# The last stage of edge attention: the norm is applied by ScalarE, a low part is made by GpSimd, and TensorE gets products that nobody reads

### What does this kernel compute?

```python
attn = ex / denom[src]
Vt = Xv[:, dst].transpose(1, 0, 2, 3)
Y = jax.ops.segment_sum(attn[..., None] * Vt, src, num_segments=n)
Y = Y.transpose(1, 0, 2, 3).reshape(bt, n, d)
return Y @ W_out.T
...
x = _layernorm(x + _L2_gnn_ref(...), axis=-1)     # (x - m) / sqrt(v + eps)
x = _layernorm(x + _L3_gnn_ref(x, L3_gnn_W, adj), axis=-1)
```

### Which lines change?

Applying the norm, `(sum - mean) * rstd`, becomes on VectorE a small operation `shift = -mean * rstd` for the four row groups, and on ScalarE four activations `sum * rstd + shift`. The low part of the weighted values goes from VectorE to GpSimd. TensorE gets a fifth PSUM bank into which it makes unread products: 16 ahead of the stage, two after each scatter and two after each output product, and 16 at the end as before.

```diff
 class Norm:
+    def dve_shift(self, dve, g, n):
+        k = n % self.slots
+        wait(dve, self.rooted, g, n)
+        dve.scalar_tensor_tensor(self.shift[:, k, :], self.mean_var[:, k, :, 0], -1.0, self.rstd[:, k, :],
+                                 ALU.mult, ALU.mult).then_inc(self.shifted.sem, 1)
+
+    def act_apply(self, act, g, n, out):
+        k = n % self.slots
+        wait(act, self.shifted, g, n)
+        for c in range(C):
+            last = act.activation(out(c), self.sum[:, k, c, :], ACT.Identity, bias=self.shift[:, k, c:c + 1],
+                                  scale=self.rstd[:, k, c:c + 1])
+        last.then_inc(self.normed.sem, 1)
...
 def _(pool):
+                def av_low(g, n):
+                    wait_apart(pool, av_hi, g, n)
+                    pool.tensor_tensor(av_s[:, n % 2, 1], av[:, n % 2], f(av_s[:, n % 2, 0]),
+                                       ALU.subtract).then_inc(av_lo.sem, 1)
-                staggered(pool, ((0, weighted), (3, lambda g, n: norm.pool_root(pool, g, n))))
+                staggered(pool, ((0, weighted), (1, av_low), (3, lambda g, n: norm.pool_root(pool, g, n))))
...
 def _(act):
-                staggered(act, ((1, av_high), (2, y_high)))
+                def apply(g, n):
+                    norm.act_apply(act, g, n, lambda c: rows(g, n)[:, :, c].rearrange("p a d -> p (a d)"))
+                staggered(act, ((1, av_high), (2, y_high), (4, apply)))
...
 def _(dve):
-                staggered(dve, ((1, av_low), (2, y_low), (3, statistics), (4, apply)))
+                staggered(dve, ((2, y_low), (3, statistics), (4, lambda g, n: norm.dve_shift(dve, g, n))))
...
 def _(pe):
-                staggered(pe, ((1, to_sources), (2, output)))
-                for _ in range(16):
-                    pe.matmul(ps[:, 0], w_s[:, 0, 2], scatter[:, 0], start=True, stop=True)
+                def keep_clock(count):
+                    for _ in range(count):
+                        pe.matmul(ps[:, 4], w_s[:, 0, 2], scatter[:, 0], start=True, stop=True)
+                keep_clock(16)
+                staggered(pe, ((1, to_sources), (1, lambda g, n: keep_clock(2)), (2, output),
+                               (2, lambda g, n: keep_clock(2))))
+                keep_clock(16)
```

More of the change, by code:

```diff
@@ L111, in __init__ @@
         self.rstd = sb("rstd", [P, slots, C])
+        self.shift = sb("shift", [P, slots, C])
         self.power = sb("power", [P, C])
@@ L115, in __init__ @@
         self.eps_added, self.rooted, self.normed = c("eps_added"), c("rooted"), c("normed")
+        self.shifted = c("shifted")
     def dve_stats(self, dve, g, n):
@@ L149, in dve_apply, with start_dve, start_act @@
         last.then_inc(self.normed.sem, 1)
-    def start_dve(self, dve):
-        credit(dve, self.summed, self.counted, self.averaged, self.normed)
+    def dve_shift(self, dve, g, n):
[10 more added lines that the diff above has]
+        last.then_inc(self.normed.sem, 1)
+    def start_dve(self, dve, apply=True):
+        credit(dve, self.summed, self.counted, self.averaged, self.normed if apply else self.shifted)
+    def start_act(self, act):
+        credit(act, self.normed)
     def start_pool(self, pool):
@@ L1387, in edge_attention @@
             norm = Norm(nc, tmp, "ln2", GB, aside)
-            ps = tmp.enter_context(nc.psum_tensor("y_banks", [P, 4, N], F32))
+            ps = tmp.enter_context(nc.psum_tensor("y_banks", [P, 5, N], F32))
             av_done, av_hi, av_lo, y_ready, y_hi, y_lo, o_ready = (
@@ L1396, in _ @@
             def _(pool):
-                credit(pool, av_done)
+                credit(pool, av_done, av_lo)
                 norm.start_pool(pool)
@@ L1412, in _ @@
                 credit(act, av_hi, y_hi)
+                norm.start_act(act)
                 def av_high(g, n):
@@ L1422, in y_high @@
                     act.copy(y_s[:, n % 2, 0], ps[:, n % 2]).then_inc(y_hi.sem, 1)
-                staggered(act, ((1, av_high), (2, y_high)))
+                def apply(g, n):
+                    norm.act_apply(act, g, n, lambda c: rows(g, n)[:, :, c].rearrange("p a d -> p (a d)"))
+                staggered(act, ((1, av_high), (2, y_high), (4, apply)))
             @block.vector
             def _(dve):
[L1427 to L1433, removed]
+                credit(dve, y_lo)
+                norm.start_dve(dve, apply=False)
                 def y_low(g, n):
@@ L1445, in statistics @@
                     norm.dve_stats(dve, g, n)
-                def apply(g, n):
-                    norm.dve_apply(dve, g, n, lambda c: rows(g, n)[:, :, c].rearrange("p a d -> p (a d)"))
-                staggered(dve, ((1, av_low), (2, y_low), (3, statistics), (4, apply)))
+                staggered(dve, ((2, y_low), (3, statistics), (4, lambda g, n: norm.dve_shift(dve, g, n))))
             @block.tensor
```

### Where does the old version spend its time?

The page is one execution under the profiler, slowest core; times in us unless marked ns, Lnnn a source line. Parts: engine busy times, 40 slices in busy tenths (PEclk is TensorE's granted clock), DMA queues, the critical chain, the costliest instruction groups (busy, mean ns, idle before and its releaser), DMA issues. The chain is left out here.

```text
span 1539.9 us, 25595 instructions
## 1 busy us (share of the span) xinstructions
PE 1373.0 (89%) x7903; PEld 1222.5 (79%) x7903; DVE 892.9 (58%) x2585; ACT 724.6 (47%) x1335; POOL 286.0 (19%) x334
## 2 busy tenths in 40 slices
PE   5799999996879979979978559588999999999997
PEld 3688888895759959958968548476899999999997
DVE  6723433433466776776766673793336666666664
ACT  2211111020255455455455324221547888888885
POOL 0044243312110020020000222254011111212011
PEclk9999999999699989989998769778558999999998
DMA  6000000001100000000000020003112333332320
GB/s 176 0 34 23 7 20 14 14 0 35 53 1 1 1 0 0 0 0 0 0 0 1 12 94 0 1 0 75 38 31 66 70 75 68 68 74 61 75 49 21
DMA packets 39353, 48.44 MB, mean 31 GB/s; under 512 B 5494, under 2 KB 23420, under 8 KB 39036
## 3 DMA queue, kind: packets, MB, share of 16 engines
q1 hardware_dynamic: 39292, 47.69, 12.3%
HBM read 18.31 MB, written 4.19 MB: 15 GB/s over the span
## 5 line engine op out<-in xcount | busy, mean ns | idle before, releaser
L1835 PEld LDWEIGHTS t_banks<-t_v,t_prob 128*128 128x128 f32 x2048 | 289.9, 205 | 24.1
L1835 PE MATMUL t_banks<-t_v,t_prob 128*128 128x66 f32 x2048 | 275.8, 282 | 0.0
L1721 DVE CUSTOM_DVE_ANT_0 t_masked<-t_banks,t_mask 128x512 f32<-128x512 f32 x256 | 176.1, 689 | 117.2 <-PE t_banks L1805 116.4
L876 ACT ACTIVATE d_gates<-d_banks,d_gate_bias 128x256 f32<-128x256 f32 (+2 forms) x312 | 158.9, 565 | 31.2 <-PE d_banks L98 27.0
L1650 ACT ACTIVATE t_prob<-t_banks 128x512 f32<-128x512 f32 x256 | 152.7, 597 | 39.6 <-PE t_banks L1822 36.0
L1655 ACT COPY t_banks<-t_mask_t 128x512 f32<-128x512 f32 x256 | 151.0, 590 | 9.7 <-PE t_banks L1880 1.6
L96 PE MATMUL d_banks<-d_h_split,d_wih_split 128*128 128x256 f32 (+2 forms) x312 | 106.9, 343 | 23.2 <-DVE d_h_split L927 18.5
L1822 PE MATMUL t_banks<-t_stack 98*128 98x512 f32 x256 | 124.2, 485 | 1.6 <-ACT t_stack L1682 1.2
L134 POOL TENSOR_SCALAR ln_var_eps<-ln_mean_var 128x4 f32<-128x4 f32 x48 | 12.9, 269 | 514.0 <-DVE ln_mean_var L126 514.0
L1805 PE MATMUL t_banks<-t_stack 96*128 96x512 f32 x256 | 107.6, 422 | 0.4 <-DVE t_low L1721 0.4
L98 PE MATMUL d_banks<-d_h_split,d_wih_split 128*128 128x256 f32 (+2 forms) x312 | 105.1, 337 | 0.0
(11 more groups left out here) (352 smaller groups left out, 3414.9 us busy)
## 6 DMA issues: line engine op xcount, KB each, us to landing
t_stack<-t_qk SPq DMA_DIRECT2D x192, 128.0 KB, 2.4
x_all<-in_x SPq DMA_DIRECT2D x16, 256.0 KB, 5.5
xt<-in_xT SPq DMA_DIRECT2D x16, 256.0 KB, 2.6
out<-x_all SPq DMA_DIRECT2D x16, 256.0 KB, 2.3
s_adjt<-in_adjT SPq DMA_DIRECT2D x1, 1024.0 KB, 5.8
s_adj<-in_adj SPq DMA_DIRECT2D x1, 1024.0 KB, 8.0
d_at<-in_adjT SPq DMA_DIRECT2D x1, 1024.0 KB, 5.0
d_wih<-in_WihT SPq DMA_DIRECT2D x1, 1024.0 KB, 5.1
```

What stands on the lines that cost most here:

```text
L876: act.activation(gates[:, k % 2, GATE[gate], 0:columns(k)], ps[:, n % RING, 0:columns(k)], ACT.Tanh, bias=gate_b[:, p - 1, GATE[gate]:GATE ...
L1721: dve.tensor_tensor_reduce(masked[:, t % 2], ps[:, S + t % 2], mask[:, c], 1.0, -BIG, ALU.add, ALU.min, low[:, m % 4, c:c + 1]).then_inc(m ...
L1835: last = pe.matmul(ps[:, O + m % 2, 2 * q * (DH + 1):2 * (q + 1) * (DH + 1)], prob[:, m % 4, c, q * P:(q + 1) * P], v_w[:, j, c, two:two + ...
```

### What were the times without the change?

| what | value |
|---|---|
| median of 3 runs | 1538.39 us (1535.29 to 1540.23) |
| the profiled execution's own time | 1541.73 us |
| its span in the profile | 1539.9 us |
| busy over the span: TensorE, VectorE, ScalarE, GpSimd | 89%, 58%, 47%, 19% |
| TensorE products of the stage, first and last start | 977.0 and 1039.4 us |
| last operation of the stage's norm ends | 1046.3 us |
| granted clock, 1000 to 1010 us and 1010 to 1020 us | 0.53 and 1.00 |
| granted clock, 1100 to 1160 us (attention, TensorE busy throughout) | 0.50 |

### Did it help?

The kernel now needs 1.4% more time.

| | before | changed |
|---|---|---|
| time, us | 1537.56 (10 runs, 1534.56 to 1542.22) | 1557.37 to 1562.17 in the runs that are compared |
| ratio | | 1.0142, 95% interval 1.0122 to 1.0163 |
| stage of the change, in the profile | 71.7 us | 92.6 us |
| one slot of the stage, low part of `y` to low part of `y`, the first and the last left out | 3.97 to 4.29 us, mean of twelve 4.04 | 5.36 to 5.38 us |

The changed kernel is slower by 1.4%, 21.8 us between the means, 1538.0 and 1559.8. Six of twelve executions of the changed kernel took 1769 to 1817 us, with a mean granted clock of 0.78 to 0.81 in place of 0.92; the comparison leaves these out. The profile shown here is of one of them: its TensorE stayed at half its clock for most of attention, which comes after the stage, so it is read only up to the end of the stage.

What follows compares the result with a forecast made beforehand. The prediction took VectorE to bound the kernel where the change acts. Slots at 11 to 12 us, the head at 3 us and a tail within 1 us came to about 14 us more, 1552 us, range 1538 to 1567.

Steps and rivals of the forecast that it cites:

- ScalarE and VectorE take turns: In each slot of the stage, VectorE's 2.84 us and ScalarE's applies and casts, about 1.15 and 0.9 us, don't overlap.
- A slot of 5.0 us in place of 4.2: One slot of the stage takes about 5.0 us with hand-overs, where it took about 4.2 us before.
- Some 14 slots, 11 to 12 us: Over some 14 slots of the stage, the longer slot adds 11 to 12 us.
- The head, 3 us: At the stage's head, sixteen unread products take 5.5 to 7 us where TensorE waited only 2.5: 3 us more.
- The tail, within 1 us: At the end of the stage, the time changes by no more than 1 us.
- GpSimd stays under the slot: In each slot, GpSimd with the low part takes some 3.2 us, under the slot's about 5.0 us.
- The unread products fit the waits: In the slots, TensorE's four fills a batch take 1.4 us and fit its waits at full clock.
- The other side, a gain of 20 us if the clock kept up in attention: In attention, new timing keeps TensorE's clock up: 20 us back, about 1532 us; chance of faster 0.15.

### Why was the prediction right, and where its sizes were off?

The prediction was slower by 14 us, 1552 us, from 1538 to 1567; measured were 21.8 us more, 1557 to 1562 us. The direction and the mechanism were right; the sum was short by a third. This holds for the compared executions alone. The other six of twelve, 1769 to 1817 us, lie far above the range; in the one of them that was profiled, attention took 702 us in place of 493, and for that the sum had no term.

**The main cause: ScalarE and VectorE take turns.** The prediction read it from the order of the lists: VectorE makes the shift at the end of its slot, ScalarE's apply waits for it and stands ahead of the two casts, and VectorE's next slot begins with what the second cast releases. In the changed kernel VectorE is idle for 2.60 us in each slot until that cast, and ScalarE for 2.95 us until the shift; a slot takes 5.37 us, 2.92 of VectorE alone and 2.45 of ScalarE alone, where it took 4.04 before. The kernel before had no such wait: there VectorE was idle for the cast for 2.9 us in the whole stage, in the changed one for 41.7. Three altered kernels show that this is the cause. With the same operations on the same engines, the apply one place later in ScalarE's list and four buffers in place of two, the stage took 77.0 us in place of 92.6. With the order alone altered it took 83.5. With the apply back on VectorE it took 78.9. Before the change it was 71.7. The 5.3 us between 77.0 and 71.7 are 2.6 of the head, below, and 2.8 in slots, which are not taken apart further.

**A slot of 5.0 us in place of 4.2.** This step failed in size, at both ends. Of the 5.37 us, VectorE's 2.92 are close to the 2.84 predicted; ScalarE's 2.45 are not. The apply was put at 1.15 us, from a ScalarE copy of the same shape that took 0.30 us; it took 1.65 us, since one activation with a scale and a bias for each partition took 0.482 us in the mean, and its neighbours start about 0.39 us apart:

```profile
L165 ACT ACTIVATE x_all<-ln_sum,ln_shift,ln_rstd 128x128 f32 x48 | 19.8, 482 | 36.0 <-DVE ln_shift L157 36.0
```

The Trainium skill, page "ScalarE: Activation LUTs", section "What ACT_TABLE_LOAD costs", says that each such operand adds about 93 ns to the fixed part and that activations in a row overlap by about as much; by its figures, as an estimate, one takes 186 + 107 + 186 = 479 ns and four 1.64 us, and the trace agrees with 482 ns and 1.65 us. The casts with their hand-over came to 0.80 us, a little under what they were put at. And the slot before was not 4.2 us, which is that of the two longest, 4.21 and 4.29, but 4.04 us in the mean of twelve. So a slot cost 1.33 us more and not 0.8.

**Some 14 slots, 11 to 12 us.** From the first low part of `y` to the last it was 57.7 us before and 74.7 after: 17.0 us. Thirteen of the fifteen intervals grew, by 1.08 to 1.95 us each, and the first two were 0.9 us shorter together. So the count was nearly right, and the size of one was the error above.

**The head, 3 us.** Right to within 0.4 us. The sixteen unread products ahead of the stage kept TensorE from its first scatter. From the start of the stage to the first low part of `y` it was 4.5 us before and 7.1 after: 2.6 us. Without the unread products of head and slots it was 4.9. With the unread products alone put into the kernel before it was 7.1 as well, and the stage grew by 2.0 us.

**The tail, within 1 us.** From the last low part of `y` to the end it was 9.6 us, and 10.9 after: 1.3 us, a little over. The three terms are 17.0 + 2.6 + 1.3 = 20.9 us, the whole growth of the stage.

**GpSimd stays under the slot.** Right in this kernel, where it was busy for some 2.7 of 5.37 us: the low part takes it 0.73 us and took VectorE 0.41, yet with the low part back on VectorE the stage was 92.8 us, as long as with the full change. It would not be free elsewhere. With the apply on VectorE, so that no turn hides it, the stage was 78.9 us, 5.2 more than the 73.7 of the kernel before with the unread products alone, from which it differs in the low part only. About 2 of the 5.2 us are one slot that ran at half clock, 6.04 us. So what a part costs depends on what else bounds the slot, and the parts' costs don't add.

**The unread products fit the waits.** Right: without those of the head and the slots the stage was only 1.2 us shorter and the slot the same 5.37 us, though TensorE then ran at a granted clock of 0.50 from 1000 us on. One early slot, 6.49 us, did wait for TensorE.

**The other side, a gain of 20 us if the clock kept up in attention.** It did not come in the compared executions, whose loss is that of the stage to within a microsecond. Gains of that size do occur: the kernel before with the unread products alone took 1540 us in one execution and 1516 and 1518 in two others, at a mean clock of 0.94 in place of 0.926, though no trace shows where. But the clock also went the other way, in half the executions of the changed kernel. No run here shows why. That half of them kept the length of attention is not something the prediction foresaw; there it had luck.

### What carries over to other kernels?

Before an operation is moved to an idle engine, write down for one slot the order on both engines, and follow what each waits for around the circle. If the moved operation waits for the last operation of the other engine's slot and stands ahead of what starts its next one, the busy times of the two engines add and no longer overlap. If the sum is longer than what bounded the loop before, here 5.37 us against 4.04, freeing the bounding engine makes the loop slower. The cure is in the order and the buffers and costs no work; here it took back 15.6 of 20.9 us, which is not yet a gain over the kernel before. Let the moved operation consume what the slot before has made, and give its input enough buffers that nobody waits for its end.

### What did the runs show of the hardware?

TensorE stayed at half its clock (1.2 of 2.4 GHz) while it was busy without a pause. It fell there 33 to 38 us into attention in each of the eight profiles. Before that TensorE had been busy for 70 to 94% of the time at a granted clock of 0.81 to 1.00, in windows of 10 us; from there on it was busy without a pause. The stretch ended about 1163 us in the kernel before, 1228 in the changed kernel without unread products in head and slots, 1327 in the changed kernel with the low part on VectorE, and 1629 in the changed kernel. Windows of the kernel before and of the changed one:

```profile
1100.00:1120.00 20.00, 20.00 (x81) 18.33 (x81) 6.38 (x20) 9.24 (x17) 0.00 (x0) 0.50 0.09 21
```

```profile
1400.00:1500.00 100.00, 100.00 (x410) 92.59 (x409) 35.92 (x127) 47.52 (x82) 8.68 (x10) 0.50 0.17 38
```

The Trainium skill, page "TensorE: Matmul & The Clock Gate", Part 1, section "What's actually happening", says that "the default state is throttled, and activity releases the throttle". In the stage of the change the rows fit that: with the unread products alone in the kernel before the clock was 1.00 from 980 to 1040 us, in the changed kernel, which has them too, 0.75 to 1.00, and in the changed kernel without them 0.50 from 1000 to 1040 us. In attention they don't: 100 of 100 us busy at 0.50. Here the measurement decides, and what ends such a stretch stays open. The kernel before had it for some 78 us in its profile, the changed kernel for some 525, and attention took 493 and 702 us: how long the stretch lasts moved single executions by more than the whole change did.
